# Graph attention in two layers: a bank for each kind of distance, softmax in two slots, and sums copied last

## The chip, the cores and the metric

One core of a Trainium2 chip runs the whole program. The metric is the time of one execution on the device in microseconds (us). TensorE does the matrix products, VectorE (DVE in rows), ScalarE (ACT) and GpSimd (POOL) the rest, SyncE (SP) sends most DMAs; the gathers are sent by GpSimd.

## The reference

12500 nodes of 128 features, 212500 edges sorted by their destination `dst`. Both layers start from `h = relu(layernorm(x))` and add to x.

```python
# layer 0, 4 heads of 32
a   = einsum('ehd,ehd->eh', q[src], k[dst]) / sqrt(32)
sa  = edge_softmax(a, dst)               # over the edges of a node
agg = segment_sum(v[src] * sa, dst)      # then a gate with skip, a norm, a PReLU
# layer 1
e   = leaky_relu(e_src[src] + e_dst[dst]);  a  = edge_softmax(e, dst)
e2  = leaky_relu(e_edge + e_dst[dst]);      a2 = edge_softmax(e2, dst)
h   = h_dst + segment_sum(a * h_src[src], dst) + segment_sum(a2 * h_edge, dst)
```

## The kernel before, in words

The program is a row of phases: tables of indices, node tables of layer 0, the edge pass of layer 0, gate and norm, node tables of layer 1, the edge pass of layer 1, the end. The change lies in `edge_pass(layer)`, called once for each layer.

An edge pass takes the edges in groups of 512 (four tiles of 128), 416 groups in all. Time is cut into **slots**, written out by hand: in slot k each engine runs its step for group k and for earlier groups. Eight groups are a block (BLK), and 16 slots are the body of a hardware loop (RING); at the start of each pass through it VectorE, ScalarE and TensorE load registers (offsets of the sums) from memory. Slots are named here by k modulo 16, or beyond it where a step runs over.

What happens for a group r, and in which slot:

- GpSimd gathers the rows of `src` (q and v, or the source features) with four indirect DMAs (L584) into a ring of 16 places. It waits for the tile of indices of its block and for the messages of group r-16, which free the place.
- slot r: TensorE computes the transposed distances between each edge's node and the group's first (`distances_T`, L604) into the bank `ps_dist`; ScalarE turns them into a one-hot matrix (`one_hot_T`, L698).
- slot r+1: TensorE brings the values of `dst` to the edges (`side`; L613 in layer 0, L619 and L620 in layer 1). In layer 0 VectorE makes logits (`edge_logits`, L787 and L792); in layer 1 ScalarE copies values to the ring (`edge_values`, L705).
- once a block, in the slots 1 to 4 of the next block: softmax. TensorE transposes the logits (`rows`, L626 or L634), in layer 1 behind VectorE's `block_logits` (L802 to L807) and with a copy by ScalarE (L741); VectorE takes the maximum (`take_max`, L847 on; `end_max`, to L883), ScalarE the exponential (`exponentials`, L710), VectorE the total (`take_total`, L893 on; `end_total`, whose weights leave at L931). In slot 5 TensorE transposes the weights (`turn_weights`, L642), and TensorE's later steps stand behind it.
- slot r+13 (LAG_MSG): TensorE computes the distances the other way (`distances_N`, L656), also into `ps_dist`; ScalarE makes the one-hot matrix (`one_hot`, L715); VectorE multiplies values by weights (`messages`, L818).
- slot r+14 (LAG_AGG): TensorE sums the messages of each node (`aggregate`, L667; rows of the trace show 8 matmuls a slot in layer 0, 16 in layer 1).
- slot r+15 (LAG_JOIN): VectorE joins the first node with the group before (`join_nodes`, L829 and L831), ScalarE copies the sums out (`evacuate`, L725), which waits for L831, and in layer 1 VectorE adds the second half to the copy (`add_sums`, L837), which waits for L725.

The order inside a slot. TensorE: distances_T, side, rows, turn_weights, distances_N, aggregate. ScalarE: one_hot_T, evacuate, edge_values, exponentials, the copy L741, one_hot. VectorE: edge_logits, join_nodes, block_logits, messages, add_sums, and last the softmax part. Because both kinds of distance use one bank, distances_T of a slot waits for one_hot of the slot before, and distances_N waits for one_hot_T.

SyncE sends the index tiles (L544) two blocks deep and the rows of `dst` (L553, L555); its first DMA of a pass waits for `s_zero`, which VectorE gives when its fills (L750 to L758) are over.

## Time and profile before

| | us |
|---|---|
| median of 3 runs | 5200.56 (5195.06 to 5202.38) |
| the profiled execution, own time | 5208.52 |
| its span in the trace | 5206.7 |
| TensorE (matmuls) busy | 3488.7 (67%) |
| VectorE busy | 3325.3 (64%) |
| ScalarE busy | 1962.4 (38%) |
| GpSimd busy | 3291.1 (63%) |

The median is 8 us under the profiled execution, whose rows are used below. A row of the trace gives the start in us from the start of the span, the duration, engine and line, and in brackets how long the engine was idle before it and what ended that. A start that follows with no bracket came right behind its engine's earlier work. "issue" means that the trace shows no work of others that was waited for; register loads fall under it. The mean granted clock of TensorE is a share of 2.4 GHz.

### The profile page before, as it was taken

What the parts mean: (1) busy time and instruction counts of PE and PEld (TensorE: products, weight loads), DVE (VectorE), ACT (ScalarE), POOL (GpSimd) and SP (SyncE); (2) the same over time, 40 slices, a digit from 0 to 9 for tenths busy, and PEclk for the clock granted to TensorE, in tenths of its full rate; (3) what the DMA queues carried; (4) which work ended last, traced back from release to release, by engine and by line L of the source; (5) the groups of instructions that cost most, each with busy time, mean ns of one, the idle gap of its engine ahead of it and who ended that gap; (6) DMA issues with size and microseconds to landing.
All of it is one profiled execution on the core that took longest, in us unless ns stands there. A gap on an engine that the chain in (4) does not pass through costs nothing. (4 is left out here: it accounts for less than half of the span.)

```text
span 5206.7 us, 102323 instructions
## 1 busy us (share of the span) xinstructions
PE 3488.7 (67%) x23782; PEld 3054.9 (59%) x23783; DVE 3325.3 (64%) x9454; ACT 1962.4 (38%) x4313; POOL 3291.1 (63%) x3357
## 2 busy tenths in 40 slices
PE   0856666666666666667203478888888888888886
PEld 0345555555555555556102267777777777777775
DVE  5555555656565555656695267777777777777776
ACT  0523333333333333333233244444444444444443
POOL 0077777777777777772350277777777777777771
PEclk9967788888788888877557688998989898898897
DMA  5665555555555555552301655554545455454544
GB/s 127 212 170 164 161 161 161 163 166 165 158 165 160 165 158 166 165 158 64 103 0 56 94 120 116 116 119 113 117 112 120 114 116 116 115 115 114 120 114 115
DMA packets 898714, 681.19 MB, mean 131 GB/s; under 512 B 440125, under 2 KB 742322, under 8 KB 898355
## 3 DMA queue, kind: packets, MB, share of 16 engines
q1 hardware_dynamic: 765547, 349.89, 26.8%
q0 software_dynamic: 133120, 330.78, 24.4%
q8 instruction: 17, 0.28, 0.0%
q14 instruction: 30, 0.25, 0.0%
HBM read 628.32 MB, written 51.80 MB: 131 GB/s over the span
## 5 line engine op out<-in xcount | busy, mean ns | idle before, releaser
L584 POOL DMA_INDIRECT ARENA<-qv_table,ARENA x1664 | 1575.2, 947 | 816.0 <-issue 481.1
L584 POOL DMA_INDIRECT ARENA<-hs_table,ARENA x1664 | 1585.9, 953 | 755.6 <-issue 487.0
L667 PE MATMUL banks<-ARENA 128*128 128x128 f32 x9984 | 1549.8, 314 | 121.2 <-issue 119.7
L667 PEld LDWEIGHTS banks<-ARENA 128*128 128x128 f32 x9984 | 1425.6, 225 | 162.2 <-issue 161.5
L698 ACT ACTIVATE ARENA<-banks 128x512 f32<-128x512 f32 (+1 forms) x832 | 497.1, 598 | 946.8 <-PE banks L604 836.5
L604 PE MATMUL banks<-ARENA,NODE 128*128 128x512 bf16 x832 | 358.1, 430 | 709.8 <-ACT ARENA L715 692.0
L818 DVE TENSOR_TENSOR ARENA<-ARENA,banks 128x512 f32<-128x512 f32 (+1 forms) x832 | 785.6, 944 | 0.1
L787 DVE TENSOR_TENSOR ARENA<-ARENA,banks 128x512 f32<-128x512 f32 x416 | 286.2, 688 | 770.7 <-PE banks L613 616.0
L620 PE MATMUL banks<-ARENA 128*128 128x132 f32 x3328 | 673.7, 337 | 0.0
L725 ACT COPY SUM<-banks 128x512 f32 x416 | 244.1, 587 | 1111.3 <-DVE ARENA L831 1103.8
L613 PE MATMUL banks<-ARENA 128*128 128x128 f32 x3328 | 600.3, 340 | 20.5 <-DVE ARENA L787 18.1
L613 PEld LDWEIGHTS banks<-ARENA 128*128 128x128 f32 x3328 | 557.4, 248 | 52.1 <-issue 28.0
L620 PEld LDWEIGHTS banks<-ARENA 128*128 128x128 f32 x3328 | 543.7, 205 | 68.9 <-issue 10.4
L604 PEld LDWEIGHTS banks<-ARENA,NODE 128*128 128x128 bf16 x832 | 86.3, 104 | 787.8 <-issue 633.5
L715 ACT ACTIVATE ARENA<-banks 128x512 f32<-128x512 f32 x832 | 505.6, 608 | 48.1 <-PE banks L656 46.7
L656 PE MATMUL banks<-NODE,ARENA 128*128 128x128 bf16 x3328 | 378.5, 245 | 93.7 <-ACT ARENA L698 55.1
L725 ACT COPY ARENA<-banks 128x512 f32<-128x512 f32 x416 | 242.8, 584 | 464.4 <-DVE ARENA L831 460.0
L829 DVE TENSOR_TENSOR banks<-ARENA,banks 128x1 f32<-128x1 f32 (+1 forms) x832 | 131.9, 159 | 376.5 <-PE banks L667 187.7
L656 PEld LDWEIGHTS banks<-NODE,ARENA 128*128 128x128 bf16 x3328 | 285.8, 111 | 133.8 <-ACT ARENA L698 59.9
L705 ACT COPY ARENA<-banks 128x288 f32<-128x288 f32 x832 | 292.5, 405 | 135.0 <-PE banks L620 128.2
L792 DVE TENSOR_REDUCE ARENA<-ARENA 128x16 f32<-128x512 f32 x416 | 286.1, 688 | 14.3
L619 PE MATMUL banks<-ARENA 128*128 128x12 bf16 x1664 | 289.3, 174 | 8.0 <-ACT ARENA L705 5.0
(169 smaller groups left out, 3550.3 us busy)
## 6 DMA issues: line engine op xcount, KB each, us to landing
ARENA<-ks_table SPq DMA_DIRECT2D x1664, 64.0 KB
ARENA<-in_xe_T SPq DMA_DIRECT2D x416, 256.0 KB
ARENA<-qv_table,ARENA POOLq DMA_INDIRECT x1664
ARENA<-flag_table SPq DMA_DIRECT2D x416, 64.0 KB
ARENA<-ed_table SPq DMA_DIRECT2D x1664, 3.0 KB
ARENA<-hs_table,ARENA POOLq DMA_INDIRECT x1664
qv_table<-ARENA SPq DMA_DIRECT2D x100, 128.0 KB
ks_table<-ARENA SPq DMA_DIRECT2D x100, 128.0 KB
```

The lines of the kernel that those rows point to most:

```text
L584: pool.indirect_dma_start(out=ring[k][:, j * width:j * width + row], out_offset=None, in_=table, in_offset=bass.IndirectOffsetOnAxis(ap=in ...
L604: nc.tensor.matmul(ps_dist, NODE[:, s, :], dist_T[b], start=True, stop=True).then_inc(s_distT[k % 4], 1)
L613: last = nc.tensor.matmul(tile(ps_side[r % 2], j), tile(hot, j), tile(win, j), start=True, stop=True)
L619: nc.tensor.matmul(bank[:, VAL:VED], tile(hot, j), win[:, j * PARTS * H:(j + 1) * PARTS * H], start=True, stop=True)
L620: last = nc.tensor.matmul(bank[:, 0:VAL], tile(xe[r % 4], j), edge_rhs, start=True, stop=True)
L656: last = nc.tensor.matmul(tile(ps_dist, j), tile(dist_N[b % 2], j), NODE[:, s, :], start=True, stop=True)
L667: last = nc.tensor.matmul(at, tile(msg[r % 2], j * S + s), tile(onehot[r % 2], j), start=j == 0, stop=j == GT - 1, skip_group_check=True)
L698: nc.scalar.activation(onehotT[k % 2], ps_dist, ACT.Relu, bias=1.0, scale=-1.0).then_inc(s_hotT[k % 4], 1)
L705: last = nc.scalar.copy(to[:, 2 * q:2 * q + 2, 1, :], ps_side[q][:, 0:2 * VED].rearrange("p (t v) -> p t v", v=VED))
L715: nc.scalar.activation(onehot[r % 2], ps_dist, ACT.Relu, bias=1.0, scale=-1.0).then_inc(s_hot[r % 4], 1)
L725: nc.scalar.copy(to, ps_agg[r % 2][:, 0, :]).then_inc(s_evac[r % 4], 1)
L818: v.tensor_tensor(msg[r % 2].rearrange("p (t h d) -> p t h d", h=H, d=HD), values.rearrange("p t (h d) -> p t h d", h=H), w.unsqueeze(3).b ...
```

## The change

In layer 0 distances_T keeps the bank 0 and distances_N gets bank 6, so the waits of one kind on the other's one-hot matrix go; distances_N waits for its own one_hot of the slot before. LAG_MSG is 12 instead of 13 and all that follows it comes a slot earlier. take_max and end_max stand in slot 1 of a block, take_total and end_total in slot 2 (before 1, 2, 3, 4), the exponentials in slot 2, and turn_weights in slot 4. Layer 1 keeps its one bank, its lag and its softmax slots. In both layers evacuate becomes ScalarE's last step of a slot, and one_hot gets a wait for the sums of two groups before. The first index tile is sent ahead of the wait for `s_zero`.

```diff
-            ps_dist, ps_side, ps_weight = psum[0], (psum[1], psum[2]), psum[3][:, 0:SE]
+            ps_distT, ps_distN = (psum[0], psum[6]) if layer == 0 else (psum[0], psum[0])
+            ps_side, ps_weight = (psum[1], psum[2]), psum[3][:, 0:SE]
...
-            LAG_MSG, LAG_AGG, LAG_JOIN = BLK + 5, BLK + 6, BLK + 7
+            AT_MAX, AT_MAX_END, AT_TOTAL, AT_TOTAL_END = (1, 1, 2, 2) if layer == 0 else (1, 2, 3, 4)
+            LAG_MSG = BLK + (4 if layer == 0 else 5)
+            LAG_AGG, LAG_JOIN = LAG_MSG + 1, LAG_MSG + 2
...
                 def _(sp):
+                    sp.dma_start(index[0], A["src_tiles"][:, 0:TB]).then_inc(s_index[0], 16)
                     sp.wait_ge(s_zero, 1)
...
-                                sp.dma_start(index[b], cols(A["src_tiles"], (i * 2 + b) * TB, TB)).then_inc(s_index[b], 16)
+                                if b or not isinstance(i, int):
+                                    sp.dma_start(index[b], cols(A["src_tiles"], (i * 2 + b) * TB, TB)).then_inc(s_index[b], 16)
...
                         done(pe, s_hotT, i, k - 1)
-                        done(pe, s_hot, i, k - LAG_MSG - 1)
-                        if layer == 1 and s == 2:
-                            block_done(pe, s_raw, i, b - 1)
-                        nc.tensor.matmul(ps_dist, NODE[:, s, :], dist_T[b], start=True, stop=True).then_inc(s_distT[k % 4], 1)
+                        if layer == 1:
+                            done(pe, s_hot, i, k - LAG_MSG - 1)
+                            if s == 2:
+                                block_done(pe, s_raw, i, b - 1)
+                        nc.tensor.matmul(ps_distT, NODE[:, s, :], dist_T[b], start=True, stop=True).then_inc(s_distT[k % 4], 1)
...
-                        if edges_left:
+                        if layer == 1 and edges_left:
                             done(pe, s_hotT, i, r + LAG_MSG)
                         else:
                             done(pe, s_hot, i, r - 1)
...
-                            if k % BLK == 5 and valid(k - LAG_MSG):
+                            if k % BLK == LAG_MSG - BLK and valid(k - LAG_MSG):
                                 turn_weights(i, k // BLK - 1)
...
                         done(act, s_distN, i, r)
-                        nc.scalar.activation(onehot[r % 2], ps_dist, ACT.Relu, bias=1.0, scale=-1.0).then_inc(s_hot[r % 4], 1)
+                        done(act, s_agg, i, r - 2)
+                        nc.scalar.activation(onehot[r % 2], ps_distN, ACT.Relu, bias=1.0, scale=-1.0).then_inc(s_hot[r % 4], 1)
...
                                 one_hot_T(i, k)
-                            if valid(k - LAG_JOIN):
-                                evacuate(i, k - LAG_JOIN, firsts[k] if layer == 0 else None)
                             if layer == 1 and valid(k - 1):
                                 edge_values(i, k - 1)
-                            if k % BLK == 3 and valid(k - BLK - 3):
+                            if k % BLK == AT_TOTAL and valid(k - BLK - AT_TOTAL):
                                 exponentials(i, k // BLK - 1)
...
                                 one_hot(i, k - LAG_MSG)
+                            if valid(k - LAG_JOIN):
+                                evacuate(i, k - LAG_JOIN, firsts[k] if layer == 0 else None)
...
-                            if k % BLK == 1 and valid(k - BLK - 1):
-                                take_max(i, k // BLK - 1)
...
-                            if k % BLK == 4 and valid(k - BLK - 4):
-                                end_total(i, k // BLK - 1)
+                            for part, at in ((take_max, AT_MAX), (end_max, AT_MAX_END), (take_total, AT_TOTAL), (end_total, AT_TOTAL_END)):
+                                if k % BLK == at and valid(k - BLK - at):
+                                    part(i, k // BLK - 1)
```

ScalarE in layer 1, the start of slot 1 of the loop before the change, with the semaphores that each row waits for. They bear the names of their first use, so those of layer 1 read e0 too. L698 is one_hot_T, L725 evacuate, L705 edge_values, L741 the copy of the transposed logits, L715 one_hot.

```order
L698 ACTIVATE ARENA<-banks 128x512 [waits e0_side3,e0_distT1]
L725 COPY ARENA<-banks 128x512 [waits e0_sum1,e0_kept2]
L705 COPY ARENA<-banks 128x2x144 [waits e0_msg3,e0_side0]
L705 COPY ARENA<-banks 128x2x144
L741 COPY ARENA<-banks 128x256 [waits e0_rows1]
L136 REGISTER_ALU
L715 ACTIVATE ARENA<-banks 128x512 [waits e0_distN0]
```

The same slot of the same engine now; L704, L711, L746, L722 and L732 are the new numbers of L698, L705, L741, L715 and L725.

```order
L704 ACTIVATE ARENA<-banks 128x512 [waits e0_side3,e0_distT1]
L711 COPY ARENA<-banks 128x2x144 [waits e0_msg3,e0_side0]
L711 COPY ARENA<-banks 128x2x144
L746 COPY ARENA<-banks 128x256 [waits e0_rows1]
L136 REGISTER_ALU
L722 ACTIVATE ARENA<-banks 128x512 [waits e0_agg2,e0_distN0]
L732 COPY ARENA<-banks 128x512 [waits e0_sum1,e0_kept2]
```

The copy of the sums moved from the second place to the last, behind the waits for the side values, the transposed logits and the distances.

TensorE in layer 0, one slot before the change: L604 is distances_T, L613 side, L656 distances_N, L667 aggregate.

```order
L604 MATMUL banks<-ARENA,NODE 128x512 [waits e0_hot2,e0_hotT3,set_tables]
L613 MATMUL banks<-ARENA 128x128 [waits e0_used1,t0_hT2,e0_hotT3]
L613 MATMUL banks<-ARENA 128x128 x3
L136 REGISTER_ALU
L656 MATMUL banks<-NODE,ARENA 128x128 [waits e0_hotT0]
L656 MATMUL banks<-NODE,ARENA 128x128 x3
L667 MATMUL banks<-ARENA 128x128 [waits e0_evac0,e0_msg2,e0_hot2]
```

The slot with the same waits now, where L610, L619, L662 and L673 are those four.

```order
L610 MATMUL banks<-ARENA,NODE 128x512 [waits e0_hotT3,set_tables]
L619 MATMUL banks<-ARENA 128x128 [waits e0_used1,t0_hT2,e0_hotT3]
L619 MATMUL banks<-ARENA 128x128 x3
L662 MATMUL banks<-NODE,ARENA 128x128 [waits e0_hot3]
L662 MATMUL banks<-NODE,ARENA 128x128 x3
L673 MATMUL banks<-ARENA 128x128 [waits e0_evac1,e0_msg3,e0_hot3]
```

distances_T no longer waits for one_hot (e0_hot), and distances_N waits for one_hot of the slot before instead of one_hot_T of its own slot.

## Rows read from the trace of the kernel before

**Rows 1.** Stretches: us, PE, PEld, DVE, ACT, POOL busy (instructions), clock, DMA share, GB/s
```profile
1000.00:1500.00 500.00, 326.85 (x2061) 292.24 (x2061) 299.17 (x904) 166.64 (x315) 366.42 (x387) 0.81 0.58 163
3000.00:4000.00 1000.00, 821.58 (x6394) 746.39 (x6395) 717.74 (x2024) 459.07 (x1031) 748.15 (x784) 0.89 0.51 116
```
**Rows 2.** Timeline of GpSimd, layer 0, two gathers
```profile
252.20 0.95 POOL L584 DMA_INDIRECT ARENA<-qv_table,ARENA  x1 [0.30 <-issue]
...
2332.59 0.94 POOL L584 DMA_INDIRECT ARENA<-qv_table,ARENA  x1 [0.85 <-DVE ARENA L818]
```
**Rows 3.** Stretches of layer 0, L584 alone: us, POOL busy (gathers), clock, DMA share, GB/s
```profile
248.20:569.30 321.10, 242.69 (x257) 0.74 0.61 168
569.30:2394.90 1825.60, 1332.17 (x1408) 0.82 0.58 162
```
**Rows 4.** Stretches of both passes, L604 alone, one a slot: us, PE busy (slots), clock
```profile
1000.00:2000.00 1000.00, 83.79 (x193) 0.82 0.58 162
3050.00:4050.00 1000.00, 78.99 (x194) 0.90 0.51 116
```
**Rows 5.** Timelines of ScalarE and TensorE, one slot of layer 0
```profile
1206.38 0.59 ACT L725 COPY SUM<-banks 128x512 f32 x1 [2.22 <-DVE ARENA L831]
1206.86 0.60 ACT L715 ACTIVATE ARENA<-banks 128x512 f32<-128x512 f32 x1
...
1207.61 0.38 PE L604 MATMUL banks<-ARENA,NODE 128*128 128x512 bf16 x1 [2.03 <-ACT ARENA L715]
```
**Rows 6.** Timelines, layer 0: side matmuls at 1.2 GHz, VectorE at the loop's start
```profile
1226.64 1.91 PE L613 MATMUL banks<-ARENA 128*128 128x128 f32 x8
...
1244.51 0.69 DVE L787 TENSOR_TENSOR ARENA<-ARENA,banks 128x512 f32<-128x512 f32 x1 [3.65 <-issue]
```
**Rows 7.** Timelines of all engines, start and end of layer 0's pass
```profile
242.31 1.09 DVE L750 MEMSET ARENA<- 128x256 uint32 x4 [5.05 <-PEq L83]
245.56 0.35 SPq L544 DMA_DIRECT2D ARENA<-in_src_tiles  x1
248.29 1.10 POOL L584 DMA_INDIRECT ARENA<-qv_table,ARENA  x1 [244.20 <-DMA ARENA<-in_src_tiles]
255.71 0.69 DVE L787 TENSOR_TENSOR ARENA<-ARENA,banks 128x512 f32<-128x512 f32 x1 [10.18 <-DMA ARENA<-qv_table,ARENA]
...
2394.28 0.95 POOL L584 DMA_INDIRECT ARENA<-qv_table,ARENA  x1 [0.30 <-issue]
2422.75 0.47 PE L642 MATMUL banks<-ident,ARENA 128*128 128x128 f32 x1 [3.08 <-DVE ARENA L931]
2441.15 0.59 ACT L725 COPY SUM<-banks 128x512 f32 x1 [0.40 <-DVE ARENA L831]
```
**Rows 8.** Timelines of VectorE and SyncE, start of layer 1's pass
```profile
2946.35 1.09 DVE L750 MEMSET ARENA<- 128x256 uint32 x4 [29.19 <-PEq L83]
2953.75 0.42 SPq L544 DMA_DIRECT2D ARENA<-in_src_tiles  x1
2998.63 0.86 DVE L802 TENSOR_REDUCE ARENA<-ARENA 128x128 f32<-128x384 f32 x1 [42.70 <-DMA ARENA<-hs_table,ARENA]
```
**Rows 9.** Timelines, layer 1, slots 9 to 13; last all waits of 3050 to 5050 us
```profile
4160.06 0.38 PE L656 MATMUL banks<-NODE,ARENA 128*128 128x128 bf16 x4 [0.55 <-ACT ARENA L741]
4160.48 0.60 ACT L715 ACTIVATE ARENA<-banks 128x512 f32<-128x512 f32 x1 [0.56 <-PE banks L656]
4160.06 0.68 DVE L837 TENSOR_TENSOR SUM<-ARENA,banks 128x512 f32 x1
...
4178.34 0.44 PE L642 MATMUL banks<-ident,ARENA 128*128 128x128 f32 x2 [2.87 <-DVE ARENA L931]
...
PE banks L642 <- DVE ARENA L931: 137.3, 48, 2.9
```
**Rows 10.** Timeline of VectorE, last slots of layer 1's pass
```profile
5155.62 0.69 DVE L837 TENSOR_TENSOR SUM<-ARENA,banks 128x512 f32 x1 [0.75 <-ACT ARENA L725]
```
**Rows 11.** Timeline of VectorE, layer 1, start of a pass through the loop
```profile
4196.36 0.17 DVE L829 TENSOR_TENSOR banks<-ARENA,banks 128x2 f32<-128x2 f32 x1 [7.08 <-issue]
```

More of the change, by code:

```diff
@@ L655, in distances_N @@
                         for j in range(GT):
-                            last = nc.tensor.matmul(tile(ps_dist, j), tile(dist_N[b % 2], j), NODE[:, s, :], start=True, stop=True)
+                            last = nc.tensor.matmul(tile(ps_distN, j), tile(dist_N[b % 2], j), NODE[:, s, :], start=True, stop=True)
                         last.then_inc(s_distN[r % 4], 1)
@@ L697, in one_hot_T @@
                         done(act, s_side, i, k - 2)
-                        nc.scalar.activation(onehotT[k % 2], ps_dist, ACT.Relu, bias=1.0, scale=-1.0).then_inc(s_hotT[k % 4], 1)
+                        nc.scalar.activation(onehotT[k % 2], ps_distT, ACT.Relu, bias=1.0, scale=-1.0).then_inc(s_hotT[k % 4], 1)
                     def edge_values(i, r):
@@ L952, in step_dve @@
                                 add_sums(i, k - LAG_JOIN, firsts[k])
-                            if k % BLK == 1 and valid(k - BLK - 1):
-                                take_max(i, k // BLK - 1)
-                            if k % BLK == 2 and valid(k - BLK - 2):
-                                end_max(i, k // BLK - 1)
-                            if k % BLK == 3 and valid(k - BLK - 3):
-                                take_total(i, k // BLK - 1)
-                            if k % BLK == 4 and valid(k - BLK - 4):
-                                end_total(i, k // BLK - 1)
+                            for part, at in ((take_max, AT_MAX), (end_max, AT_MAX_END), (take_total, AT_TOTAL), (end_total, AT_TOTAL_END)):
+                                if k % BLK == at and valid(k - BLK - at):
+                                    part(i, k // BLK - 1)
                     sweep(dve, step_dve)
```

## The prediction

> **What bounds the kernel now.** I read the stretches table first, then GpSimd's gathers, then the slots of each edge pass, last the starts and ends of the passes. Two edge passes fill the time: from 248.3 to 2441.7 us (layer 0) and from 2956 to 5158 us (layer 1). In neither is an engine full: in layer 0 TensorE is busy 65%, VectorE 60%, in layer 1 TensorE 82%, VectorE 72% [rows 1]. So the order of waits decides.
>
> GpSimd issues four gathers a slot, each 0.95 us with 0.30 us behind it [rows 2]: 5.0 us a slot is a floor under both passes. In the first eight blocks of layer 0 it ran at that floor, 257 gathers in 321.1 us, 1.254 us each with small extras; the other 1408 took 1825.6 us, 1.297 each [rows 3], because it then waits for a ring place that VectorE's messages free (0.85 us in the row of 2332.59 [rows 2]). So layer 0's compute is slightly slower than the gathers: 193 slots in 1000 us are 5.18 us a slot; layer 1 has 194, 5.155 us a slot [rows 4].
>
> Why compute needs that in layer 0: the second matrix of distances (L656) and the first (L604) share a bank, so TensorE's next slot waits for ScalarE's one_hot, which stands behind the sums' copy, which waits for VectorE's join. The copy starts at 1206.38, one_hot at 1206.86, L604 at 1207.61 after 2.03 us of waiting [rows 5]. One full loop in TensorE, VectorE and ScalarE is one slot.
>
> **The change, part by part.**
>
> *Layer 0's separate banks, copy last, lag 12, softmax in two slots.* The loop is cut: TensorE may run a slot ahead, and messages come a slot earlier, so a ring place is freed earlier. What can compute then do? VectorE is busy 299.2 of 500 us [rows 1], 24.7 us in a block of eight slots (8 x 5.18 = 41.4 us); add half of the 3.65 us that it loads registers for once in 16 slots [rows 6] and about 2 us of short waits of its own: 29 us. TensorE is busy 27.1 us of 41.4 at the present clock. Both are under the 40.1 us of 32 gathers (32 x 1.254). The two heavy slots make VectorE late by a few us, which four slots of gathers ahead cover. So layer 0 becomes gather-bound from end to end. The 1663 steps from first to last gather take 1663 x 1.254 = 2086 us, where they took 2394.3 - 248.3 = 2146 [rows 3, 7]: **-60 us**. Bounds: -67 (1663 x 1.25, no extras at all) and 0 (TensorE's clock, below).
>
> *Layer 0's end.* Now the last sums leave 47.5 us after the last gather (2394.28 to 2441.74), of which 19 us lie behind the weights' transposing at 2422.75 [rows 7]. When compute waits for gathers it is right behind the last one: the data are there 3.5 us after an issue (252.20 to 255.71 [rows 2, 7]); VectorE's register load, the last logits, the slot's messages and the next slot's take it to 8 us, the softmax in two slots takes 7.7 us more, and the 19 us follow unchanged: 34.7 us. **-12.8 us** (-6 to -16).
>
> *First index tile.* It is sent at 245.56, when VectorE's fills end, and the gather starts at 248.29; the block begins by 242.31 [rows 7]. Sent then, layer 0's gathers start **3.2 us** earlier, all of it kept, since gathers pace the pass. In layer 1 2953.75 becomes 2946.4, and the first logits of a block wait for gathers until 2998.63 [rows 8]: **-7.1 us**; the other DMAs of that queue come 0.4 us later, behind VectorE's fills anyway. If SyncE leaves the block before late, both are nothing.
>
> *Layer 1's copy last in ScalarE's slot.* Nothing else changes there: same bank, same lag. VectorE's add_sums (L837) waits for that copy and stands in front of the softmax part of its slot. Take slot 9. Today the copy is done long before, and L837 starts at 4160.06, when the messages are out [rows 9]. Afterwards the copy is behind one_hot, which waits for L656 (4160.06) and starts at 4160.48; 0.5 us later starts the copy (the spacing of 1206.38 and 1206.86), which takes 0.59 us [rows 5], and L837 follows it by 0.1, as it does where it waits for the copy already, in the pass's last slots [rows 10]: 4160.48 + 0.50 + 0.59 + 0.1 = 4161.7. Besides, slot 8's sum already ends 0.4 us late by the same steps, and shifts the logits and L656. So the maximum starts 2.1 us late. In slot 10 the same detour adds 0.2 us, in slot 11 the exponentials and the copy behind them another 0.2; slot 12 adds nothing. The weights come 2.5 us later, and they are what TensorE waits for at 4178.34, already with 2.87 us idle, as in 48 blocks of 2000 us, 137.3 us in all [rows 9]: all of it is on the path. Where TensorE leads (slots 14 to 16) nothing is regained: its L604 follows its own sums. At the start of each loop pass (slots 16 and 17, which are 0 and 1) VectorE loads registers for 7.08 us [rows 11]; this load starts behind slot 15's sum, 1.6 us late, and slots 17 to 19 add 2.0 more: 3.6 us. Today TensorE idles there behind ScalarE; the new order frees it, but the block's logits come from VectorE, so that is not worth anything. Sums are copied from slot 15 on, so the delay meets 25 blocks whose softmax falls in slots 9 to 13 of the loop's 16 and 26 with it in slots 1 to 5: 25 x 2.5 + 26 x 3.6 = **+156 us**. Bounds: 0 (all hidden) and +200 (each wait also costs clock: matmuls at 1.2 GHz behind a longer idle time, of which L613's 1.91 us is one [rows 6]).
>
> The Trainium skill ("Perfetto Trace Analysis", Identifying the Most-Contended Engine) says to find the engine with the highest occupancy and work on that one. By that rule TensorE, at 82%, is layer 1's engine and delays on VectorE cost nothing; the sum would be rival A's. The trace speaks against it with the 2.87 us for which TensorE stood before the weights.
>
> **Sum** against the profiled execution (5208.5 us): -3.2 - 60 - 12.8 - 7.1 + 156 = +73, 5281.5. The median shown is 5200.56, 8 us lower, so 5273.6; I say **5274 us**. About 0.2% (10 us) is what a measurement here tells from no change.
>
> **Rivals.**
> A. *Layer 1 hides its delays* (the other side). GpSimd paces layer 1 too, in part: 5.155 us a slot against 5.02. If add_sums' wait falls into time in which VectorE waited anyway, layer 1 only gains its 7 us: 5200.6 - 76 - 7 = 5118 us. It decides when a pair of blocks loses under (76 + 7)/26 = 3.2 us, against my 6.1. For it: VectorE is busy only 72%. Against: the 2.87 us, and L837's 0.75 us of waiting for the copy in the pass's last slots, where the copy really is late [rows 10]. Chance 0.12.
> B. *Layer 0 does not gain, for TensorE's clock.* In the first eight blocks, where gathers paced, the granted clock was 0.74, later 0.82 [rows 3]. If waiting for gathers holds it at 1.2 GHz, a slot's matmuls take 1.91 us for L613, as much for the equally many of the sums, and 0.4 to 0.6 for each kind of distance, 4.6 to 5.0 us, and a block with its two transposes 38 to 41 us: at the upper end no faster than now. Then 5200.6 - 3.2 - 7 + 156 - 13 = 5334 us. Against: at 4.6 the block still fits under 40.1. Chance 0.14. The Trainium skill ("TensorE: Matmul & The Clock Gate", What's actually happening) says that the throttled clock is the default and activity releases it, which would make more idle time in layer 0 dearer. The clocks of 0.74 and 0.82 lean its way.
> C. *Half of layer 1's loss*: slots 9 and 17 cost what I say, the rest is absorbed by waits that VectorE has for TensorE's sums; +78 instead of +156, 5196 us, no change to speak of. Chance 0.08.
> Forecast: 0.66, with 5235 to 5310 as its own range.
>
> **How the numbers follow.** The range must leave out A and little else: 5195 to 5340. Faster by over 0.2%: A, part of C, 0.15. Within: 0.05. Slower: the forecast and B, 0.80.
>
> **What would show it.** First to last gather in layer 0 2080 to 2095 us, hardly a wait of GpSimd for messages, and VectorE's logits waiting for gathers; one_hot's wait gone from the first distances. In layer 1 add_sums waiting for the copy in slots 9 and 17, about 5.54 us a slot (5.155 + 6.1/16; 181 in 1000 us instead of 194), TensorE's wait for the weights over 5 us. Wrong: 194 or more slots in 1000 us in layer 1 (A), or over 2130 us between layer 0's first and last gather (B).

## The result and the profile after

The changed kernel takes 5333.45 us (median of 4 runs, 5310.13 to 5354.85), the kernel before beside it 5200.51: a ratio of 1.0252, with a 95% interval of 1.0223 to 1.0282. It is 133 us slower; the forecast was 73 us slower. The profiled execution of the changed kernel has a span of 5351.9 us, 145.2 more than that of the kernel before; the rows below add up to these 145. The changed kernel's four executions come in two pairs, 5310 and 5313 us at a mean granted clock of 0.817, and 5354 and 5355 us at 0.807 and 0.805; the profiled one is of the second pair, some 20 us above the median, so a difference from its time or rows below is uncertain by about as much.

I read in the order of the prediction. First the stretches of both passes, to be held against [rows 1]:

```profile
1000.00:1500.00 500.00, 330.36 (x2111) 303.32 (x2112) 307.49 (x930) 166.93 (x323) 378.35 (x400) 0.79 0.60 168
3000.00:4000.00 1000.00, 769.57 (x5805) 698.08 (x5804) 655.61 (x1832) 419.16 (x931) 669.33 (x700) 0.85 0.45 104
```

Layer 0 issues 400 gathers in 500 us where it issued 387, layer 1 700 in 1000 us where it issued 784. One pass got faster and the other slower, by more. Layer 0's gathers alone (L589 now), against [rows 3], and one L610 a slot in both passes, against [rows 4]:

```profile
245.90:566.90 321.00, 242.82 (x257) 0.77 0.61 171
566.90:2329.60 1762.70, 1334.04 (x1408) 0.80 0.59 167
```

```profile
1000.00:2000.00 1000.00, 96.26 (x200) 23.73 (x200) 0.81 0.60 168
3050.00:4050.00 1000.00, 74.71 (x175) 19.08 (x175) 0.85 0.45 104
```

The 1408 later gathers now take 1762.7 us, 1.252 each: all of layer 0 runs at the gathers' floor, 5.0 us a slot. Layer 1 does 175 slots in 1000 us, 5.71 us each, where it did 194.

The starts and ends of the passes, from the timelines of SyncE, VectorE, GpSimd, ScalarE, against [rows 7, 8]:

```profile
243.42 0.35 SPq L531 DMA_DIRECT2D ARENA<-in_src_tiles  x1
246.08 1.10 POOL L589 DMA_INDIRECT ARENA<-qv_table,ARENA  x1 [241.99 <-DMA ARENA<-in_src_tiles]
...
2328.75 0.95 POOL L589 DMA_INDIRECT ARENA<-qv_table,ARENA  x1 [0.30 <-issue]
2362.44 0.59 ACT L732 COPY SUM<-banks 128x512 f32 x1 [0.58 <-DVE ARENA L838]
...
2865.75 0.36 SPq L531 DMA_DIRECT2D ARENA<-in_src_tiles  x1
2865.87 1.09 DVE L757 MEMSET ARENA<- 128x256 uint32 x4 [29.16 <-PEq L83]
2910.39 0.86 DVE L809 TENSOR_REDUCE ARENA<-ARENA 128x128 f32<-128x384 f32 x1 [34.46 <-DMA ARENA<-hs_table,ARENA]
```

Layer 0's last sums leave at 2363.0 instead of 2441.7, 78.7 us earlier. The phases between (last sums to layer 1's first fill) take 502.8 us, 1.8 less. From the first fill to layer 1's first logits it is 44.5 us instead of 52.3, 7.8 less. From those logits to the last sums it is 2392.3 us instead of 2159.0, **233.4 more**; these are the last copies, of the kernel before and of the changed one:

```profile
5157.02 0.59 ACT L725 COPY ARENA<-banks 128x512 f32<-128x512 f32 x1 [1.52 <-DVE ARENA L831]
```

```profile
5302.14 0.58 ACT L732 COPY ARENA<-banks 128x512 f32<-128x512 f32 x1 [1.59 <-DVE ARENA L838]
```

The sum is -78.7 - 1.8 - 7.8 + 233.4 = +145.1.

What layer 1 waits for, in the list of all waits from 3050 to 5050 us (sum, times, longest). The first row is of the kernel before (L634 is now L640), which waited 2.87 us for the weights [rows 9] and 1.4 us, in one block of two, for the logits.

```profile
PE banks L634 <- DVE ARENA L807: 34.0, 24, 1.5
```

```profile
DVE SUM L844 <- ACT ARENA L732: 354.0, 186, 2.5
PE banks L648 <- DVE ARENA L938: 202.2, 44, 4.6
PE banks L640 <- DVE ARENA L814: 194.2, 43, 7.5
```

add_sums (L844) waits for the copy in 186 slots. TensorE waits 4.6 us for the weights of a block, and for the logits 7.4 us (slot 1) and 1.7 us (slot 9) in turn. Here is the shorter of the two, in slot 9, on TensorE, ScalarE and VectorE:

```profile
4191.97 0.38 PE L610 MATMUL banks<-ARENA,NODE 128*128 128x512 bf16 x1
...
4195.44 0.69 PE L640 MATMUL banks<-ident,ARENA 128*128 128x128 f32 x2 [1.74 <-DVE ARENA L814]
4197.06 3.72 PE L673 MATMUL banks<-ARENA 128*128 128x128 f32 x16
4201.08 0.79 PE L626 MATMUL banks<-ARENA 128*128 128x132 f32 x2
4203.30 2.02 PE L673 MATMUL banks<-ARENA 128*128 128x128 f32 x16
...
4197.30 0.60 ACT L722 ACTIVATE ARENA<-banks 128x512 f32<-128x512 f32 x1 [0.76 <-PE banks L662]
4197.80 0.58 ACT L732 COPY ARENA<-banks 128x512 f32<-128x512 f32 x1
...
4198.51 0.69 DVE L844 TENSOR_TENSOR SUM<-ARENA,banks 128x512 f32 x1 [1.99 <-ACT ARENA L732]
4204.94 0.69 DVE L844 TENSOR_TENSOR SUM<-ARENA,banks 128x512 f32 x1 [2.48 <-ACT ARENA L732]
```

The chain one_hot, copy, add_sums stands as predicted: the copy starts 0.50 us behind one_hot and add_sums 0.71 us behind the copy (0.50 and 0.69 were predicted). From the slot's first distances (4191.97) to add_sums it is 6.54 us, to the next slot's add_sums 12.97. In the kernel before the same two distances were 4.12 us and 7.96 us, from this row to 4160.06 [rows 9] and to the second one here:

```profile
4155.94 0.38 PE L604 MATMUL banks<-ARENA,NODE 128*128 128x512 bf16 x1
...
4163.90 0.68 DVE L837 TENSOR_TENSOR SUM<-ARENA,banks 128x512 f32 x1
```

So slot 9 is 2.4 us late (2.1 were predicted) and slot 10 5.0 us (2.3 were). What I had not priced is the 3.72 us: 16 matmuls of sums that take 2.02 us a slot later. The granted clock of these stretches of TensorE shows why (the last but two number of a row):

```profile
4192.00:4195.40 3.40, 1.70 (x15) 1.33 (x12) 2.73 (x7) 1.30 (x3) 2.49 (x4) 0.99 0.63 155
4195.40:4197.00 1.60, 1.01 (x6) 0.64 (x7) 1.12 (x1) 0.37 (x1) 1.30 (x2) 0.50 0.66 177
4197.00:4201.00 4.00, 4.00 (x20) 3.67 (x18) 2.48 (x9) 1.07 (x2) 3.09 (x4) 0.50 0.59 131
```

Before the wait of 1.74 us the clock is 2.4 GHz, behind it 1.2 GHz for the slot's sums and the next slot's first matmuls. Slot 10's distances come 2.4 us late, 1.7 us of it for these sums, and from them to slot 10's add_sums it is another 2.6 us more than before: its side matmuls are in part slow too, and the detour stands there again. The weights of this block are transposed 27.5 us behind slot 9's distances, where it was 22.4 us before [rows 9]: 5.1 us late.

The pass as a whole shows which block pays. The mean time from one transposing of weights to the next, without the ends of the pass, is 48.3 us into slot 5, where it was 44.6 (3.7 more; 3.6 were predicted), and 43.8 us into slot 13, where it was 38.3 (5.5 more; 2.5 were predicted); 25 x 5.5 + 26 x 3.7 is 234.

### The profile page after: what moved, and what is told of

It is laid out like the page before. It is cut to its first block and busy times, and to the rows that moved or that the text cites. A ratio compares the mean times of both kernels' runs of the same rounds, so it can differ in the third digit from the quotient of the medians.

```text
span 5351.9 us, 102798 instructions
## 1 busy us (share of the span) xinstructions
PE 3514.7 (66%) x23782; PEld 3098.7 (58%) x23783; DVE 3335.2 (62%) x9454; ACT 1957.8 (37%) x4313; POOL 3299.8 (62%) x3357
## 5 line engine op out<-in xcount | busy, mean ns | idle before, releaser
L589 POOL DMA_INDIRECT ARENA<-hs_table,ARENA x1664 | 1592.9, 957 | 966.9 <-issue 466.7
L589 POOL DMA_INDIRECT ARENA<-qv_table,ARENA x1664 | 1577.0, 948 | 748.6 <-issue 487.2
L673 PE MATMUL banks<-ARENA 128*128 128x128 f32 x9984 | 1602.3, 321 | 393.1 <-ACT SUM L732 360.1
L673 PEld LDWEIGHTS banks<-ARENA 128*128 128x128 f32 x9984 | 1463.7, 230 | 454.1 <-issue 446.8
L704 ACT ACTIVATE ARENA<-banks 128x512 f32<-128x512 f32 (+1 forms) x832 | 499.1, 600 | 644.2 <-PE banks L610 550.9
L626 PE MATMUL banks<-ARENA 128*128 128x132 f32 x3328 | 662.7, 334 | 0.0
L722 ACT ACTIVATE ARENA<-banks 128x512 f32<-128x512 f32 x832 | 501.2, 602 | 417.5 <-PE banks L662 396.4
L732 ACT COPY SUM<-banks 128x512 f32 x416 | 243.7, 586 | 1042.0 <-DVE ARENA L838 1036.9
L619 PEld LDWEIGHTS banks<-ARENA 128*128 128x128 f32 x3328 | 579.4, 247 | 56.5 <-issue 23.1
L626 PEld LDWEIGHTS banks<-ARENA 128*128 128x128 f32 x3328 | 539.6, 204 | 80.6 <-issue 20.7
L619 PE MATMUL banks<-ARENA 128*128 128x128 f32 x3328 | 574.2, 330 | 17.3 <-DVE ARENA L794 9.3
L844 DVE TENSOR_TENSOR SUM<-ARENA,banks 128x512 f32 x416 | 286.0, 687 | 433.3 <-ACT ARENA L732 412.5
L610 PE MATMUL banks<-ARENA,NODE 128*128 128x512 bf16 x832 | 382.8, 460 | 97.9 <-ACT ARENA L704 66.9
L662 PE MATMUL banks<-NODE,ARENA 128*128 128x128 bf16 x3328 | 378.4, 246 | 77.1 <-ACT ARENA L722 47.6
L711 ACT COPY ARENA<-banks 128x288 f32<-128x288 f32 x832 | 291.3, 402 | 351.3 <-PE banks L626 348.2
L662 PEld LDWEIGHTS banks<-NODE,ARENA 128*128 128x128 bf16 x3328 | 292.9, 111 | 123.9 <-ACT ARENA L722 56.0
L648 PE MATMUL banks<-ident,ARENA 128*128 128x128 f32 x156 | 57.7, 439 | 445.1 <-DVE ARENA L938 239.4
L732 ACT COPY ARENA<-banks 128x512 f32<-128x512 f32 x416 | 246.3, 592 | 170.3 <-DVE ARENA L838 170.3
```

The costliest lines, as they stand in the source:

```text
L589: pool.indirect_dma_start(out=ring[k][:, j * width:j * width + row], out_offset=None, in_=table, in_offset=bass.IndirectOffsetOnAxis(ap=in ...
L610: nc.tensor.matmul(ps_distT, NODE[:, s, :], dist_T[b], start=True, stop=True).then_inc(s_distT[k % 4], 1)
L619: last = nc.tensor.matmul(tile(ps_side[r % 2], j), tile(hot, j), tile(win, j), start=True, stop=True)
L626: last = nc.tensor.matmul(bank[:, 0:VAL], tile(xe[r % 4], j), edge_rhs, start=True, stop=True)
L662: last = nc.tensor.matmul(tile(ps_distN, j), tile(dist_N[b % 2], j), NODE[:, s, :], start=True, stop=True)
L673: last = nc.tensor.matmul(at, tile(msg[r % 2], j * S + s), tile(onehot[r % 2], j), start=j == 0, stop=j == GT - 1, skip_group_check=True)
```

## The experiments

In each series the kernel before ran beside the others, with medians from 5195 to 5206 us. "Pace" is the time of 16 slots, the mean distance between one row of VectorE's messages and the sixteenth after it, without the ends of a pass. For the kernel before it is 82.8 us in layer 0 and 82.9 in layer 1, for the changed kernel 80.2 and 92.2.

| run | layer 0 pace | layer 1 pace | us | ratio to before, 95% |
|---|---|---|---|---|
| 1 changed, layer 1 copy second | 80.3 | 82.8 | 5125.5 | 0.9859 (0.9828-0.9889) |
| 2 before, layer 1 copy last | 82.3 | 90.5 | 5392.4 | 1.0378 (1.0344-1.0412) |
| 3 changed, add_sums behind softmax | 80.3 | 88.7 | 5265.4 | 1.0125 (1.0094-1.0157) |
| 4 changed, TensorE's wait filled | 80.1 | 88.8 | 5266.5 | 1.0126 (1.0095-1.0158) |
| 5 before, early index tile | 82.5 | 83.0 | 5190.4 | 0.9981 (0.9965-0.9996) |
| 6 before, layer 0 banks and copy last | 80.4 | 82.7 | 5134.1 | 0.9876 (0.9853-0.9899) |
| 7 before, layer 0 lag 12, softmax in 2 | 85.8 | 83.0 | 5274.8 | 1.0148 (1.0119-1.0176) |
| 8 run 1, register loads in halves | 80.4 | 80.6 | 5075.1 | 0.9762 (0.9740-0.9784) |
| 9 before, layer 0 banks alone | 80.2 | 83.1 | 5137.5 | 0.9867 (0.9851-0.9884) |
| 10 before, layer 0 copy last alone | 80.3 | 82.8 | 5132.4 | 0.9860 (0.9844-0.9877) |
| 11 changed, register loads in halves | 80.2 | 89.6 | 5291.2 | 1.0167 (1.0150-1.0184) |
| 12 run 8, lag 13, softmax in 4 | 80.2 | 80.6 | 5066.6 | 0.9735 (0.9719-0.9752) |

### Layer 1: what the copy's place costs

**Run 1** takes the suspected edit back in the changed kernel.

```diff
                                 one_hot_T(i, k)
+                            if layer == 1 and valid(k - LAG_JOIN):
+                                evacuate(i, k - LAG_JOIN, firsts[k] if layer == 0 else None)
...
-                            if valid(k - LAG_JOIN):
+                            if layer == 0 and valid(k - LAG_JOIN):
                                 evacuate(i, k - LAG_JOIN, firsts[k] if layer == 0 else None)
```

> The changed kernel, but in layer 1 ScalarE copies the sums second in its slot again; one_hot keeps its new wait for the sums of two groups before. My theory (the copy's place alone costs layer 1 its time): layer 1 falls back to 82.9 us a pass through the loop of 16 slots, the start keeps 7 us, layer 0 keeps its 80 us: 5200.5 - 80 - 7 = 5113 us, between 5105 and 5125. Rival (the added wait of one_hot, or something that layer 0 leaves behind, costs layer 1 its time): 5250 us or more, over 86 us a pass.

5125.5 us, and TensorE's two waits are as short as before: the copy's place in layer 1 costs 208 us, more than the whole loss, and the rest of the change makes the kernel 1.4% faster.

**Run 2** does the same edit alone, in the kernel before (with the wait for the sums of two groups before in one_hot).

> The kernel before, with only layer 1's copy of the sums moved last in ScalarE's slot (and one_hot's wait that this needs). My theory: layer 1's passes through the loop go from 82.9 to 92.2 us, 25 of them and the end, without the 7 us of the earlier index tile: 5200.5 + 226 + 7 = 5433 us, layer 0 unchanged. Rival (the loss needs layer 0's or the index tile's change): under 5350 us.

5392.4 us, +197. The loss does not need the other edits. It is less than the 233 us that the trace gave: its pace is 90.5 us, not 92.2. TensorE stands the same 1.7 us in slot 9, but in 12 of the 25 such blocks the sums behind it still take 2.00 us, as here; in the other 13 they take about 3.6. In the changed kernel they take 3.7 in all 25 whose records are complete.

```profile
4240.09 0.44 PE L634 MATMUL banks<-ident,ARENA 128*128 128x128 f32 x2 [1.73 <-DVE ARENA L811]
4241.31 2.00 PE L667 MATMUL banks<-ARENA 128*128 128x128 f32 x16
```

So one and the same kernel gives the price of the clock. From the logits' transposing to the weights' it is 21.3 us where the clock was kept, 22.9 where it was not (24.1 in the changed kernel, where slot 10's first matmuls are slow too, and 19.3 in the kernel before where its clock was kept). From one transposing of weights to the next the two kinds of block in run 2 differ by only 0.8 us, 41.8 against 41.0: where the clock was lost in slot 9, slot 5's sums had taken 3.1 us and not 3.7.

**Run 3** leaves the copy last and moves add_sums behind the softmax part of VectorE's slot, so that no softmax step waits for it.

```diff
-                            if layer == 1 and valid(k - LAG_JOIN):
-                                add_sums(i, k - LAG_JOIN, firsts[k])
                             for part, at in ((take_max, AT_MAX), (end_max, AT_MAX_END), (take_total, AT_TOTAL), (end_total, AT_TOTAL_END)):
                                 if k % BLK == at and valid(k - BLK - at):
                                     part(i, k // BLK - 1)
+                            if layer == 1 and valid(k - LAG_JOIN):
+                                add_sums(i, k - LAG_JOIN, firsts[k])
```

> The changed kernel with layer 1's copy still last, but VectorE's add_sums behind the softmax part of its slot instead of in front of it. My theory (the copy is late only for what stands behind add_sums): the maximum starts when the messages are out, the weights come as before the change or earlier, VectorE still waits for no copy; 5113 us again, 5100 to 5150. Rival (a late copy costs TensorE directly, since its sums wait for the bank of two groups before): over 5250 us, and TensorE's sums wait for VectorE's add_sums.

5265.4 us. The rival holds in its time (over 5250 us) and in its sign, and yet 68 of 208 us come back. The weights now leave in time, as TensorE's and VectorE's timelines show, but add_sums (L844) is then what TensorE's sums of the same slot wait for, since it frees their bank:

```profile
4132.30 0.44 PE L648 MATMUL banks<-ident,ARENA 128*128 128x128 f32 x2 [2.73 <-DVE ARENA L938]
4133.15 0.69 DVE L844 TENSOR_TENSOR SUM<-ARENA,banks 128x512 f32 x1
4133.99 3.32 PE L673 MATMUL banks<-ARENA 128*128 128x128 f32 x14 [1.03 <-DVE SUM L844]
```

So the theory held in part too: the late weights are a real piece, the wait for the logits (7.4 and 1.7 us, unchanged here) is another, and this edit adds a wait of its own.

**Run 4** tests the clock alone. Ahead of TensorE's wait for the logits it puts three matmuls whose result nothing uses, as soon as the last matmuls' operands are free; all else is the changed kernel.

```diff
                         else:
+                            done(pe, s_msg, i, rb * BLK + BLK - LAG_MSG)
+                            for _ in range(FILL):
+                                fill = nc.tensor.matmul(psum[3][:, SE:2 * SE], ident[:, :], edge_rhs[:, 0:1].broadcast_to([P, SE]), start=True, stop=True)
+                            fill.then_inc(s_fill[rb % 2], 1)
                             block_done(pe, s_logit, i, rb)
```

> The changed kernel; in layer 1 TensorE runs three more matmuls into an unused half of a bank between side and the wait for a block's logits, some 1.4 us, and VectorE's messages of that slot wait for them. Their result is not used. My theory (of the 4.9 us that slots 9 to 13 lose about 2 are TensorE at 1.2 GHz behind its 1.74 us of waiting): in slot 9 the sums take 2.0 us instead of 3.7, the side matmuls of slot 10 are fast, and 25 blocks gain about 2 us each, 50 us: 5283 us. Rival (the clock falls anyway, or TensorE's speed there is covered by VectorE): within 10 us of the changed kernel, or slower by the matmuls.

5266.5 us, 67 less (the theory had 50), with three matmuls more in each block (FILL is 3; VectorE's messages of that slot also wait for them, and the fill itself waits for earlier messages). Slot 9 of another pass through the loop, and its clock:

```profile
4148.87 0.44 PE L646 MATMUL banks<-ident,ARENA 128*128 128x128 f32 x2 [0.43 <-DVE ARENA L820]
4150.08 2.00 PE L679 MATMUL banks<-ARENA 128*128 128x128 f32 x16
```

```profile
4148.00:4150.00 2.00, 1.02 (x8) 0.41 (x7) 1.91 (x3) 0.37 (x1) 1.39 (x3) 1.00 0.68 189
4150.00:4152.00 2.00, 2.00 (x21) 1.99 (x20) 0.51 (x1) 1.07 (x2) 1.70 (x2) 1.00 0.52 95
```

The wait is filled, the clock stays at 2.4 GHz, and the sums take 2.00 us instead of 3.72, here and in all slots 9 of the middle of the pass. The time between transposings into slot 13 falls from 43.8 to 40.9 us, 2.6 more than before the change, where 2.5 were predicted; into slot 5 it falls by only 0.6. The pace falls from 92.2 to 88.8 us. Of the 9.2 us that 16 slots had lost, 3.4 came back with the fill (in medians, 67 us over 25 passes, it is 2.7); the other 5.8 stand beside the 6.1 of the prediction (2.5 + 3.6). The split is of totals: the run can't say what each single row would be at the other clock.

**Runs 8 and 11** split VectorE's load of 32 registers per 16 slots into two of 16, with the copy second (from run 1) and last (from the changed kernel). The prediction took this load [rows 11] as part of what makes slot 0 dear.

```diff
-                        lasts = registers(mybir.EngineType.DVE, last_rel, i * RING - LAG_JOIN + PAD, RING, GE - 1)
-                        if layer == 1:
-                            firsts = registers(mybir.EngineType.DVE, group_first, i * RING - LAG_JOIN + PAD, RING, n_nodes)
+                        if layer == 0:
+                            lasts = registers(mybir.EngineType.DVE, last_rel, i * RING - LAG_JOIN + PAD, RING, GE - 1)
                         for k in range(RING):
+                            if layer == 1 and k % BLK == 0:
+                                lasts = [None] * k + list(registers(mybir.EngineType.DVE, last_rel, i * RING + k - LAG_JOIN + PAD, BLK, GE - 1))
+                                firsts = [None] * k + list(registers(mybir.EngineType.DVE, group_first, i * RING + k - LAG_JOIN + PAD, BLK, n_nodes))
```

> The changed kernel with the copy of the sums back in second place in the second layer (5125 us when it ran), and VectorE's load of 32 registers per 16 slots of the second layer split into two loads of 16. Theory (with the copy early, what is left of the second layer over the pace of its gathers, 82.8 us per 16 slots against 80.3 in the first layer, is the 7 us in which VectorE loads registers and TensorE waits for the logits behind them; half as long a load is covered by the slots' slack): 80.3 to 81.5 us per 16 slots, 35 to 65 us less, 5060 to 5090 us. Rival (two shorter loads make two shorter waits, each of which still costs TensorE its clock for the sums of the slot): 82.5 to 84 us per 16 slots, 5120 to 5155 us.

> The changed kernel (copy of the sums last in both layers, 5333 us) with VectorE's load of 32 registers per 16 slots of the second layer split into two of 16. Theory (the late copy costs at the logits of slot 0 and of slot 8 of each 16, where TensorE waits 7.4 and 1.7 us for VectorE, and the split load takes 3.5 us off the first and puts it on the second): two waits of some 4 to 5 us, both with the clock lost, 91 to 93 us per 16 slots, 5300 to 5355 us. Rival (the long load alone gives the late copy its price, as it takes the slack out of the slots behind it): 82 to 86 us per 16 slots, 5110 to 5220 us.

Run 8: 5075.1 us, 50 less than run 1. The list of waits from 3050 to 5050 us, of run 1 and then of run 8, shows the same 162 to 169 us of loading, but in pieces of 3.6 us:

```profile
DVE banks L838 <- issue: 169.2, 24, 7.1
PE banks L625 <- ACT ARENA L722: 110.4, 23, 4.9
POOL ARENA L589 <- DVE ARENA L827: 60.1, 85, 2.3
```

```profile
DVE banks L838 <- issue: 161.8, 49, 3.6
PE banks L610 <- ACT ARENA L722: 44.7, 58, 1.0
POOL ARENA L589 <- DVE ARENA L827: 21.6, 71, 0.3
```

TensorE's wait of 4.9 us at the loop's start is gone, GpSimd hardly waits for messages, and layer 1 runs at 80.6 us, the gathers' pace that layer 0 has: the theory holds. Run 11: 5291.2 us, 42 less than the changed kernel, between the two expectations and nearer to the theory. The load has its own price of 42 to 50 us in either order; it is not what makes the late copy dear. The copy's place costs 216 us with the split load (run 11 less run 8), 208 with the long one, 197 in the kernel before.

### Layer 0: which of its edits brings the gain

**Run 5** is the early tile of indices alone, in both layers.

> The kernel before with the one edit that the first tile of indices is loaded ahead of the zeroing in both layers; everything else as before. Theory (the prediction's terms of 3.2 us for the first layer and 7.1 us for the second, both behind a fixed start, both passed on to the end): 5185 to 5189 us, 7 to 10 us less than the kernel before. Rival (the first layer is not bound by its gathers, so 3 us of an earlier start are lost in the fill of the ring, and in the second layer another load lands last): 0 to 4 us less, 5191 to 5195 us. In the trace the gap from VectorE's memset to the first logits of the second layer should be 44 to 46 us by the theory and 52 by the rival.

5190.4 us against 5201.9, a ratio whose interval (0.9965 to 0.9996, 2 to 18 us less) holds the 7 to 10 us of the theory and just reaches the rival's 0 to 4. The trace decides for layer 1, whose first logits come 44.6 us behind the first fill, as the theory said; for layer 0 no row shows whether the earlier start is kept to the end.

**Run 6** is the kernel before with separate banks in layer 0 and its copy last, **run 7** with the lag of 12 and the two softmax slots alone (the edits are those lines of the change's diff; runs 6, 7, 9 and 10 also have one_hot's new wait, with which layer 1 keeps its pace of 82.7 to 83.1 us).

> The kernel before with this in the first layer alone: a bank for each kind of distance and the copy of the sums last in ScalarE's slot; lag, softmax in four slots, the first index tile and the whole second layer as before. Theory (the first layer's slots were held up by the one bank that both distances share, so that the banks and the copy are what lets it go at the pace of the gathers): 16 slots 80.3 to 81.0 us in place of 82.9, 45 to 60 us less, 5135 to 5150 us. Rival (it is the shorter lag, by which the messages that free a gather's buffer come a slot sooner, that brings it): 16 slots over 82 us, 0 to 20 us less, 5175 to 5195 us.

> The kernel before with this in the first layer alone: softmax in two slots and the lag of 12 in place of 13; one bank for both distances, the copy second in ScalarE's slot, the first index tile and the whole second layer as before. Theory (the shared bank sets the pace, so the lag alone brings little): 16 slots 82 us or more, 0 to 20 us less, 5175 to 5195 us. Rival (the lag brings it): 16 slots 80.3 to 81.0 us, 45 to 60 us less, 5135 to 5150 us.

Run 6 is 68 us faster. Run 7 is 73 us **slower**, which neither side expected. With one bank TensorE can't run ahead, so each heavy softmax slot of VectorE goes straight into its wait for one_hot. GpSimd then waits less for messages (7.6 us; 19.5 before) and more for its index tiles (33.7 us; 0.9 before), which SyncE sends in the order of its program, behind its own waits for TensorE's earlier slots. The run has the lag and the softmax slots together and does not say which of the two harms. One slot of run 7 on TensorE; then the line of the first distances from 1000 to 1500 us, of run 7 and of the kernel before; then GpSimd in run 7:

```profile
1213.59 0.59 PE L608 MATMUL banks<-ARENA,NODE 128*128 128x512 bf16 x1 [4.92 <-ACT ARENA L720]
```

```profile
L608 PE MATMUL banks<-ARENA,NODE 128*128 128x512 bf16 x94 | 40.2, 428 | 167.3 <-ACT ARENA L720 167.3
```

```profile
L604 PE MATMUL banks<-ARENA,NODE 128*128 128x512 bf16 x97 | 42.2, 435 | 137.5 <-ACT ARENA L715 137.3
```

```profile
L587 POOL DMA_INDIRECT ARENA<-qv_table,ARENA x373 | 354.5, 950 | 146.7 <-issue 105.4 <-DMA ARENA<-in_src_tiles 33.7 <-DVE ARENA L823 7.6
```

**Runs 9 and 10** take run 6 apart: the banks with the copy second, and the copy last with one bank.

> The kernel before with a bank for each kind of distance in the first layer alone; the copy of the sums second in ScalarE's slot, lag 13, softmax in four slots, the rest as before. Theory (the shared bank ties TensorE's next distances to ScalarE's turn behind the copy, so the banks alone let the slots run at the gathers' pace): 80.3 to 81.0 us per 16 slots of the first layer, 5135 to 5150 us beside about 5200 before. Rival (with the banks apart the copy, in second place, still keeps the second kind of distances and the sums of the slot waiting, so both edits are needed): 82 to 83 us per 16 slots, 5175 to 5200 us.

> The kernel before with the copy of the sums last in ScalarE's slot in the first layer alone; one bank for both distances, lag 13, softmax in four slots. Theory (the first layer with one bank is held by its distances, and the copy 0.6 us later takes it out of the chain from distances to one-hot to distances, but delays VectorE's adding of the sums as it does in the second layer): 81.5 to 84 us per 16 slots, 5170 to 5225 us. Rival (the copy's place alone did it, the banks are for nothing): 80.3 to 81.0 us per 16 slots, 5135 to 5150 us.

Either edit alone does all of it: 80.2 and 80.3 us a pace, 5137.5 and 5132.4 us, beside 5134.1 for both. GpSimd from 1000 to 1500 us in run 9, and TensorE's first distances in run 10:

```profile
L587 POOL DMA_INDIRECT ARENA<-qv_table,ARENA x400 | 379.2, 948 | 121.9 <-issue 120.3 <-DVE ARENA L823 1.5
```

```profile
L608 PE MATMUL banks<-ARENA,NODE 128*128 128x512 bf16 x69 | 32.2, 466 | 2.2 <-ACT ARENA L720 2.0
```

TensorE's 137.5 us of waiting in front of its first distances are 2.2 us with the copy behind it, on the same single bank (31 of some 100 records of this line are missing there). It has other waits instead, as GpSimd now sets the pace: from 1000 to 1500 us 94.1 us at distances_N for one_hot_T and 59.4 us for the weights. The loop that held layer 0 (join, copy, one_hot, distances) is opened at either of two places, and the gain ends at the gathers' floor of 64 x 1.254 = 80.3 us, so the two don't add up.

**Run 12** puts lag 13 and four softmax slots back into run 8.

> The fastest kernel so far (copy second in the second layer and register loads in halves, 5075 us) with the first layer back at a lag of 13 and softmax in four slots, so that of the change only the banks, the copy's place in the first layer and the early tile of indices are left. Theory (the shorter lag and the softmax in two slots bring nothing once the banks are apart): 5070 to 5080 us, 80.3 to 80.6 us per 16 slots of the first layer; 3 us more at the first layer's end. Rival (they bring something of their own): 5090 us or more.

5066.6 us, 8 less than run 8 in another series; beside their own kernels before the ratios are 0.9735 and 0.9762, with intervals that touch. The shorter lag and the two-slot softmax bring nothing once gathers pace the layer. Run 12 is the fastest version found, 2.65% under the kernel before.

## Why the prediction was right or wrong

The forecast was 5274 us, with 5235 to 5310 as its own range, and 5333 us came out, slower for the reason that it gave. The wider range that was stated, to 5340, reached that far only for rival B's sake, and that the time lies in it is luck.

- **Layer 0's gathers: -60 predicted.** First to last gather 2082.7 us (2086 predicted) against 2146.0: -63. Right in mechanism and size, but credited to four edits, of which run 9 or run 10 alone is enough and one pair (run 7) harms by itself.
- **Layer 0's end: -12.8.** From the last gather's issue to the end of the last copy 34.3 us instead of 47.5: -13.2. The working counted on softmax in two slots; run 12, with four, has 33.7 us, so that part of the reason was not needed.
- **First index tile: -3.2 and -7.1.** Layer 0's first gather comes 2.5 us behind VectorE's first fill instead of 6.0 (-3.5); in layer 1 -7.8 (the prediction's own two times, 2953.75 and 2946.4, differ by 7.35, not 7.1). Run 5's -10 agrees with the sum, though its interval is wide.
- **Layer 1's copy last: +156. Here is the miss.** It measures +233.4 in the profiled execution, beyond even the upper bound of +200 (some 220 at the medians: the loss of 133 and the 88 gained elsewhere). The step that failed is the size of one of its two terms, 2.5 us for a block whose softmax falls in slots 9 to 13: 5.5 us were measured. The 3.6 us for the other block measured 3.7. Where I asked what add_sums adds in slots 9 and 10, I took TensorE's own times as fixed and gave slot 10 0.2 us. In the trace slot 10 is late by 2.6 us more than slot 9, since the wait for the logits (1.74 us, shifted by slot 8's late sum) is followed by sums at 1.2 GHz. I had put the clock's price into the bound and not into the sum, though the trace of the kernel before showed such a price: behind the 2.87 us of waiting [rows 9] its sums took 3.52 us. Run 4, with that wait filled and the clock kept, has +2.6 us for this block against my 2.5, and +3.1 for the other against 3.6.
- **TensorE's wait for the weights, "over 5 us"**: 4.6 us. The rest of the delay stands in its wait for the logits (7.4 us once in 16 slots, where it waited 4.2 us for one_hot before) and in slower sums. 175 slots in 1000 us, not 181.
- **Rival A** (layer 1 hides its delays, 5118 us) falls by runs 1 and 2. Its rule is out too: TensorE is busy 77% of layer 1 in the changed kernel and 82% before, and the delay of an engine busy 72% cost 233 us. The Trainium skill ("Perfetto Trace Analysis", Identifying the Most-Contended Engine) judges TensorE's headroom by its weight loads or its share of the peak, not by its matmuls' busy time; here the weight loads are busy 746 of 1000 us [rows 1], 75% and not the 82% that the prediction took, level with GpSimd's 748. No engine stands out in this case, and run 1 shows that the place of one step on ScalarE, busy 46%, decides.
- **Rival B** (layer 0 gains nothing, 5334 us) meets the measured time to a microsecond and is wrong all the same: layer 0 gained 79 us, at a granted clock of 0.80 (0.82 before). Two errors of it cancel, layer 0's gain left out and layer 1's loss too small. The Trainium skill ("TensorE: Matmul & The Clock Gate", What's actually happening) says that activity releases the throttle; run 4 agrees (granted clock 1.00 in its slot 9 against 0.50), in layer 1 and not in layer 0 where I looked for it.
- **Rival C** (half of layer 1's loss): falls, the loss is larger than forecast.

The Trainium skill ("Perfetto Trace Analysis", Optimizing Tensor Performance) advises to rotate independent groups of matmuls through different banks, so that one is emptied while the next is filled. Run 9 agrees with it (-69 us for one bank more); run 10 gets the same from the order of ScalarE's steps.

## What to carry to other kernels

The same move of one copy is worth -74 us alone in layer 0 (run 10) and +197 us in layer 1 (run 2). What decides is who waits behind it: in layer 0 nobody but the bank's next user, in layer 1 VectorE's add_sums, ahead of the softmax that TensorE waits for. Before a step is moved in an engine's slot, follow both the step that it lets pass and the first step of another engine that waits for it, per layer. Where several edits aim at one floor, try each alone; and where a delay lands on TensorE, price its next matmuls at either clock.

## What the runs showed of the hardware

- TensorE, at a granted clock of 0.99 until then, stood 1.74 us in the changed kernel's slot 9, and the next 5.6 us were granted 0.50: the sums took 3.72 us instead of 2.00. In the kernel before it stood 1.4 us at the same place, and its sums took 2.00 us in 18 of 25 blocks and 2.8 to 3.0 us in the others. The length of the wait alone does not decide: in run 2 the same 1.7 us were followed by sums of 2.00 us in 12 blocks and of about 3.6 us in 13. Three unused matmuls in that wait, about 1.5 us of work, brought 67 us over the pass: adding work made the kernel faster.
- GpSimd's gathers gave the same floor whatever stood around them: 1.25 us each, 80.1 to 80.6 us for 64 of them, in layer 0 of ten kernels and in layer 1 of two.
- VectorE's load of 32 registers takes 7.1 us; two of 16 take 3.6 us each. The total hardly changes, and 50 us are gained with the copy second (42 with the copy last): TensorE's wait of 4.9 us behind the long load is gone.
